# LayerNorm roots on VectorE by a cubic and a Newton step, output projections in front of the LN2 transposes, GpSimd's residual adds behind LN2

## The chip, the cores and the metric

The kernel runs on one core of one Trainium2 chip, in one launch. The metric is the device time of an execution in microseconds (us). The engines are TensorE (PE in the profile, its weight loads PEld), VectorE (DVE), ScalarE (ACT), GpSimd (POOL) and SyncE (SP, which here only issues DMAs). They run their own instruction streams and meet at semaphores.

## The reference, cut to what matters

A vision tower of depth one on 16 images of 3 x 96 x 96: 36 patches each, 576 tokens of width 256.

```python
h = patches(x) @ tok_W                      # (576, 768) @ (768, 256)

def attn(x):                                # 16 heads of 16, causal, RoPE
    qkv = layer_norm(x, g1, b1) @ Wqkv + bqkv
    q, k = rope(q), rope(k)
    x = x + softmax(q @ k.T / 4 + causal) @ v @ Wo + bo
    n = layer_norm(x, g2, b2)
    return x + gelu(n @ W1 + b1) @ W2 + b2

h = layer_norm(h + attn(h))

def ffn(x):                                 # 8 experts, the best one for each token
    e = argmax(x @ Wr + br)
    gate = softmax(x @ Wr + br)[e]
    return gate * (gelu(x @ W1[e] + b1[e]) @ W2[e] + b2[e])

h = layer_norm(h + ffn(h))
```

Every LayerNorm is (x - mean) * (variance + 1e-5) ** -0.5. This reciprocal root is what the text calls a root.

## The kernel before, in words

The 576 tokens lie in five tiles (`TILES`), four of 128 tokens and one of 64. Each engine has its own block with the order of its work written out by hand; semaphores link them. All matmuls but a few small ones are in float32.

**Embedding and LN1.** `embed` (L476) multiplies patches and weights into one bank of PSUM per tile; ScalarE copies each to `res` (L1134). VectorE takes statistics (`stats`, L843) and `normalise` (L849) makes the root and the normalised tile, for tile 0, then tiles 1 and 2 together. For tiles 3 and 4 the root is made by GpSimd (`roots(3, NT, NT)`, L1262), by the same function `inverse_root` (L330) in its longer form, and VectorE waits for it (`root_ready`) behind emptying and rotating tile 0's q and k (L910 to L913). `inverse_root` starts from an integer guess and makes three Newton steps. Each of its instructions waits for the one before (`link`). TensorE transposes the normalised tile (`transpose_tile`, L464) and ScalarE applies gain and offset on the way out of PSUM (`affine_T`, L1136).

**qkv stage.** Per tile i, TensorE runs `project_qk(i)` (L496), `project_v(i)` (L511), the transposes of LN1's tile i+2, and the transposes of the rotated q and k of tile i-2 (`turn_qk`, L520). `project_qk(i)` waits until the banks of tile i-2 are emptied. VectorE empties q and k (`empty_qk`, L869) and v (`empty_v`, L876), makes one half of the rotation in two instructions (`rotate`, L889) and masks the keys by head (`mask_keys`, L898). GpSimd makes the other half of the rotation (L1268) and adds both (L1273). v goes through a scratch in DRAM, by SP, and comes back by image.

**Softmax stage.** Images go in eight pairs. Per pair: `scores` on TensorE, maximum and difference on VectorE (`soft_in`, L925), exponential on ScalarE (`exps`), `turn_probs` (transposes of the probabilities, L574) and `values` (L587) on TensorE, ScalarE's copy between them, and the division on VectorE (`soft_out`, L935).

**Output projection and LN2.** `out_proj(i)` (L608) for a tile needs the divided pairs that cover it. `add_x2` (L941) adds the residual `mid` and takes statistics; `normalise(1, ...)` makes LN2 for tiles 0 and 1, whose root is again made by GpSimd (`roots(0, 2, NT + 2)`, L1296), and for tiles 2 to 4, whose root is VectorE's. GpSimd then adds `x2` and a bias into `res` (L1299, L1300), five tiles, each as soon as its `x2` is there (`x2_ready`); LN3 needs these sums (`hx_ready`). The up projection of the MLP (L657) takes the first two tiles for eight blocks of hidden units, then the other three; inside it stand the transposes of LN2's tiles 2, 3 and 4.

**After that.** Down projection (L673), LN3 tile by tile (L973), the router's logits with filler matmuls (`keep_busy`, L686), the ranking, the gather of tokens to experts, four fixed rounds of experts and as many spare rounds as the data ask for (two here). Each round ends in `finish` (L1091): gate, residual, a LayerNorm with one root, and an indirect DMA to the output. The last round's `finish` stands at the end of the program. Expert weights (2 MB each) come by SP: seven are issued when the last `values` is done (L395), the eighth after the up projection and all `hx_ready` (L398), the spare ones as the rounds free their places.

## Time and profile before

| | us |
|---|---|
| median of 3 runs (195.36 to 196.75) | 195.58 |
| the profiled execution | 195.3 |
| its span, first to last instruction | 193.0 |
| TensorE busy | 161.8 (84%) |
| VectorE busy | 114.3 (59%) |
| GpSimd busy | 56.4 (29%) |
| ScalarE busy | 53.2 (28%) |
| mean granted TensorE clock, of full speed | 0.947 |

Times in rows count from the span's start. A row of the timeline or of the chain gives the start, the duration and the line; "x2" is two instructions in a row, and the bracket is the idle time of the engine just before, with what ended it. A granted clock of 1.00 is the 2.4 GHz level and 0.50 the 1.2 GHz level; a value between is a mean over a stretch with both.

### The profile page before, as it was taken

Reading aid. Unit: us, or ns where it says so; the run is one execution under the profiler, and the core shown is the slowest. Engines: PE = TensorE matmul, PEld = TensorE weight load, DVE = VectorE, ACT = ScalarE, POOL = GpSimd, SP = SyncE. Lnnn points to the kernel's source line nnn. Section 1 sums busy time; section 2 is a strip of 40 time slices with the busy share of each in tenths; the row PEclk is TensorE's granted clock in tenths of the full one; section 3 lists DMA queues with packets and bytes.
Section 4 is the critical chain, followed back from the end, with each engine's and each line's share of the span. In section 5 each row is a group of like instructions: output and inputs, shape, how many; then the busy total and the mean of one; then the engine's idle time right before and its main releaser. Section 6 shows DMA issues by size and latency. Waiting matters only on the chain.

```text
span 193.0 us, 4843 instructions
## 1 busy us (share of the span) xinstructions
PE 161.8 (84%) x1958; PEld 108.1 (56%) x1958; DVE 114.3 (59%) x339; ACT 53.2 (28%) x124; POOL 56.4 (29%) x86
## 2 busy tenths in 40 slices
PE   1999959957889867899999999999999999792820
PEld 1578524525667645677788767855655555451400
DVE  0018765798699977793026876997173735715060
ACT  2003320636554313675400027033121312200000
POOL 1020386688199359500000000080302202021002
PEclk9999996999999996999999997999999999997596
DMA  5999301402500019999999900326999999996000
GB/s 169 334 416 424 158 0 58 121 27 74 98 3 5 29 44 404 428 431 431 431 428 428 431 29 5 122 74 212 397 331 396 422 428 416 419 419 245 20 7 15
DMA packets 9451, 45.03 MB, mean 233 GB/s; under 512 B 1382, under 2 KB 4457, under 8 KB 6098
## 3 DMA queue, kind: packets, MB, share of 16 engines
q1 hardware_dynamic: 8850, 43.29, 56.9%
q0 software_dynamic: 576, 1.38, 2.6%
q8 instruction: 18, 0.29, 0.6%
q14 instruction: 7, 0.06, 0.1%
HBM read 42.90 MB, written 1.97 MB: 232 GB/s over the span
## 4 chain that ended last, share of the span: by engine, by line
PE 59%; DVE 20%; DMA 9%; issue 4%; POOL 4%; ACT 2%; SPq 0%; ACTq 0%; POOLq 0%; DVEq 0%
PE bank L781 10%; PE bank L763 9%; PE bank L673 9%; DMA expert_w<-we_in 7%; PE bank L658 6%; PE bank L478 5%; PE bank L507 3%; DVE expert_w L931 2%; DVE mx L930 2%; PE bank L618 2%; DVE expert_w L859 2%; PE bank L688 2%; DVE rinv L938 2%; PE bank L472 2%; DVE scr L889 2%
## 5 line engine op out<-in xcount | busy, mean ns | idle before, releaser
L781 PE MATMUL bank<-expert_w,scr 128*32 128x256 f32 x384 | 24.8, 405 | 1.3 <-DMA expert_w<-we_in 1.3
L763 PE MATMUL bank<-expert_w,scr 128*32 128x256 f32 x384 | 22.0, 380 | 1.5 <-DMA expert_w<-we_in 1.1
L1305 POOL DMA_INDIRECT scr<-token_rows,tidi x6 | 6.2, 1034 | 53.0 <-DVE tidi L1034 52.1
L478 PE MATMUL bank<-expert_w 128*128 128x256 f32 (+1 forms) x60 | 16.4, 430 | 4.0 <-DMA expert_w<-tokw_in 4.0
L1321 POOL DMA_INDIRECT out<-res,eti x6 | 6.0, 992 | 44.6 <-DVE res L1106 44.6
L781 PEld LDWEIGHTS bank<-expert_w,scr 128*32 128x32 f32 x384 | 12.6, 117 | 11.3 <-DMA expert_w<-we_in 2.2
L1217 ACT ACTIVATE scr<-bank 128x256 f32<-128x256 f32 x24 | 9.2, 384 | 31.4 <-PE bank L763 31.4
L673 PE MATMUL bank<-w,scr 128*128 128x256 f32 (+1 forms) x80 | 17.6, 380 | 0.0
L1095 DVE SCALAR_TENSOR_TENSOR res<-bank,scr 128x256 f32<-128x256 f32 x6 | 2.9, 484 | 24.0 <-PE bank L781 24.0
L763 PEld LDWEIGHTS bank<-expert_w,scr 128*32 128x32 f32 x384 | 11.4, 110 | 10.0 <-DMA expert_w<-we_in 1.6
L658 PE MATMUL bank<-nT,expert_w 128*128 128x256 f32 (+1 forms) x64 | 16.4, 409 | 0.0
L478 PEld LDWEIGHTS bank<-expert_w 128*128 128x128 f32 (+1 forms) x60 | 11.5, 200 | 8.2 <-DMA expert_w<-tokw_in 4.0
L673 PEld LDWEIGHTS bank<-w,scr 128*128 128x128 f32 (+1 forms) x80 | 14.3, 179 | 2.9
L658 PEld LDWEIGHTS bank<-nT,expert_w 128*128 128x128 f32 x64 | 11.8, 190 | 3.5 <-ACT nT L1141 0.4
L1141 ACT ACTIVATE nT<-bank,cols 128x128 f32<-128x128 f32 (+1 forms) x20 | 7.8, 442 | 18.4 <-PE bank L472 18.4
L507 PE MATMUL bank<-expert_w,nT 128*128 128x512 f32 (+1 forms) x20 | 11.1, 685 | 1.3 <-DVE mid L876 1.3
L1283 POOL TENSOR_TENSOR expert_w<-expert_w,const 72x512 f32<-72x512 f32 x8 | 9.9, 1266 | 4.7 <-DMA expert_w<-v_scratch 4.7
L583 PE MATMUL bank<-const,expert_w 128*72 128x128 f32 x64 | 8.5, 276 | 2.7 <-ACT expert_w L1173 1.9
L1082 DVE STREAM_TRANSPOSE scr<-scr 128x256 f32<-128x256 f32 x24 | 9.0, 418 | 2.6 <-ACT scr L1217 2.6
L978 DVE TENSOR_TENSOR mid<-bank,res 128x256 f32<-128x256 f32 (+1 forms) x5 | 2.1, 419 | 13.4 <-PE bank L673 13.4
L938 DVE RECIPROCAL rinv<-bank 128x144 f32<-128x144 f32 x8 | 8.4, 1050 | 2.4 <-PE bank L604 2.4
L1200 ACT ACTIVATE scr<-bank,cols 128x256 f32<-128x256 f32 (+1 forms) x16 | 8.0, 500 | 6.6 <-PE bank L658 6.5
(155 smaller groups left out, 273.4 us busy)
## 6 DMA issues: line engine op xcount, KB each, us to landing
expert_w<-we_in SPq DMA_DIRECT2D x8, 2048.0 KB, 19.7
expert_w<-we_in SPq DMA_DIRECT2D x16, 1024.0 KB, 12.0
expert_w<-xT_in SPq DMA_DIRECT2D x6, 288.0 KB, 4.1
expert_w<-w_in SPq DMA_DIRECT2D x1, 1024.0 KB, 10.6
w<-w_in SPq DMA_DIRECT2D x1, 1024.0 KB, 12.2
const<-consts_in SPq DMA_DIRECT2D x1, 832.0 KB, 6.1
expert_w<-tokw_in SPq DMA_DIRECT2D x6, 128.0 KB, 4.3
expert_w<-wqkv_in SPq DMA_DIRECT2D x1, 768.0 KB, 8.4
```

What stands on the lines that cost most here:

```text
L478: last = pe.matmul(bank[i][0:n, 0:D], xT[:, k, t0:t0 + n], tokw[:, k, :], start=(k == 0), stop=(k == PATCH_K - 1))
L507: last = pe.matmul(bank[2 * (i % 2)][0:n, :], nT[:, k, t0:t0 + n], wqkv[:, k, 0:2 * D], start=(k == 0), stop=(k == KT - 1))
L583: last = pe.transpose(bank45[0:HG * SEQ, g * P:(g + 1) * P], prob[:, p % 2, g * HG * SEQ:(g + 1) * HG * SEQ], ident)
L658: last = pe.matmul(bank[q % 4][:, 0:h1 - h0], w1[:, k, j * P:(j + 1) * P], nT[:, k, h0:h1], start=(k == 0), stop=(k == KT - 1))
L673: last = pe.matmul(bank[(4 + i) % 8][0:n, 0:D], hidT[:, j, t0:t0 + n], w2[:, j, :], start=(j == 0), stop=(j == FT - 1))
L763: last = pe.matmul(bank[s][g * SL:(g + 1) * SL, 0:FG], xeT[:, r % 2, k, s * SL:(s + 1) * SL], w1_of(e, g, k), start=False, stop=(k == KT - 1))
L781: last = pe.matmul(y[s * SL:(s + 1) * SL, 0:D], ehT[:, r % 2, s, j * SL:(j + 1) * SL], w2_of(place(r, s), j), start=False, stop=(j == FT - 1))
L938: link(v.reciprocal(rinv[:, p % 2, :], b[:, KT * PW:2 * KT * PW]))
L1082: v.transpose(ehT[:, r % 2, s, :], eh[:, s, :]).then_inc(ehT_ready[s], 1)
L1200: a.activation(hidT[:, j, h0:h1], bank[q % 4][:, 0:h1 - h0], ACT.Gelu, bias=cols[:, 4 * KT + j:4 * KT + j + 1]).then_inc(hid_ready, 1)
L1217: a.activation(eh[:, s, :], bank[s][:, 0:FG], ACT.Gelu).then_inc(eh_ready[s], 1)
L1283: g.tensor_tensor(vb[0:R, 2 * p:2 * p + 2, :, :].rearrange("p i g c -> p i (g c)"), vrep[0:R, 2 * p:2 * p + 2, :], vm, ALU.mult)\
```

## The change

- `inverse_root` makes one cubic step and one Newton step in place of three Newton steps, in 7 instructions for one tile (8 before) and in 9 for several (11 before). The constants are scaled for it.
- GpSimd makes no roots any more. VectorE makes those of LN1's tiles 3 and 4 right behind their statistics, ahead of emptying tile 0's q and k, and those of LN2's tiles 0 and 1.
- TensorE's order around the output projection is now: values of pair 6, probability transposes of pair 7, projection 0, values of pair 7, projections 1 to 4, then the LN2 transposes of tiles 0 and 1. VectorE does the residual add of tile 0 ahead of the last division and that of tile 1 behind it.
- GpSimd waits for all five tiles of LN2 before its residual adds.

```diff
@@ -301,7 +301,6 @@
         onehot_ready = sem("onehot_ready")
         rank_mm = sem("rank_mm")
         stat_ready = sem("stat_ready")
-        root_ready = sem("root_ready")
         permb_ready = sem("permb_ready")
         tid_mm = sem("tid_mm")
         tid_ready = sem("tid_ready")
@@ -327,24 +326,22 @@
 
         block = ctx.enter_context(nc.Block())
 
-        def inverse_root(eng, link, vh, y, a, b, var, fused=True):
-
-
-
-            link(eng.tensor_scalar(vh, var, EPS, -0.5, ALU.add, ALU.mult))
+        def inverse_root(eng, link, vh, y, a, b, var):
+            def square_times(out):
+                if y.shape[1] == 1:
+                    link(eng.scalar_tensor_tensor(out=out, in0=y, scalar=y, in1=vh, op0=ALU.mult, op1=ALU.mult))
+                else:
+                    link(eng.tensor_tensor(a, y, y, ALU.mult))
+                    link(eng.tensor_tensor(out, a, vh, ALU.mult))
+
+            link(eng.tensor_scalar(vh, var, EPS, -0.5 / 3.375 ** 2, ALU.add, ALU.mult))
             link(eng.tensor_scalar(y.bitcast(I32), vh.bitcast(I32), -0.5, float(0x5F3759DF - 0x40400000),
                                    ALU.mult, ALU.add))
-            for _ in range(3):
-                if fused and y.shape[1] == 1:
-                    link(eng.scalar_tensor_tensor(out=b, in0=y, scalar=y, in1=vh, op0=ALU.mult, op1=ALU.mult))
-                else:
-                    link(eng.tensor_tensor(a, y, y, ALU.mult))
-                    link(eng.tensor_tensor(b, a, vh, ALU.mult))
-                if fused:
-                    link(eng.scalar_tensor_tensor(out=y, in0=b, scalar=1.5, in1=y, op0=ALU.add, op1=ALU.mult))
-                else:
-                    link(eng.tensor_scalar(b, b, 1.5, None, ALU.add))
-                    link(eng.tensor_tensor(y, b, y, ALU.mult))
+            square_times(b)
+            link(eng.scalar_tensor_tensor(out=a, in0=b, scalar=5.0 / 3.0, in1=b, op0=ALU.add, op1=ALU.mult))
+            link(eng.scalar_tensor_tensor(out=y, in0=a, scalar=1.25, in1=y, op0=ALU.add, op1=ALU.mult))
+            square_times(b)
+            link(eng.scalar_tensor_tensor(out=y, in0=b, scalar=2.0 / 3.0, in1=y, op0=ALU.add, op1=ALU.mult))
 
         def rounds_in_use(eng):
             eng.wait_ge(meta_ready, 2)
@@ -631,17 +628,15 @@
                     scores(p)
                 turn_probs(p - 1)
                 values(p - 2)
+            values(PAIRS - 2)
+            turn_probs(PAIRS - 1)
             out_proj(0)
-            out_proj(1)
-            turn_probs(PAIRS - 1)
-            values(PAIRS - 2)
-            out_proj(2)
             values(PAIRS - 1)
+            for i in range(1, NT):
+                out_proj(i)
+            pe.wait_ge(oT_ready, PAIRS)
             transpose_tile(1, 0)
-            out_proj(3)
-            pe.wait_ge(oT_ready, PAIRS)
             transpose_tile(1, 1)
-            out_proj(4)
 
             for s, (h0, h1) in enumerate(PARTS):
                 pe.wait_ge(nT_ready[1], -(-h1 // P))
@@ -846,14 +841,11 @@
                 link(v.bn_stats(bst[0:n, i, :], src[0:n, i, :]))
                 v.bn_aggr(mv[0:n, i, :], bst[0:n, i, :]).then_inc(stat_ready, 1)
 
-            def normalise(l, src, lo, hi, by_pool=0):
-
-                if by_pool:
-                    v.wait_ge(root_ready, by_pool)
-                else:
-                    v.wait_ge(stat_ready, seen[0])
-                    vh, y, a, b = (nw[:, j, lo:hi] for j in range(4))
-                    inverse_root(v, link, vh, y, a, b, mv[:, lo:hi, 1])
+            def normalise(l, src, lo, hi):
+
+                v.wait_ge(stat_ready, seen[0])
+                vh, y, a, b = (nw[:, j, lo:hi] for j in range(4))
+                inverse_root(v, link, vh, y, a, b, mv[:, lo:hi, 1])
                 for i in range(lo, hi):
                     n = TILES[i][1]
                     v.tensor_scalar(nrm[l][0:n, i, 0:D], src[0:n, i, :], mv[0:n, i, 0:1], nw[0:n, 1, i:i + 1],
@@ -903,18 +895,13 @@
                 for i in range(lo, hi):
                     v.wait_ge(res_ready, i + 1)
                     stats(res, i)
-                if lo < 3:
-                    normalise(0, res, lo, hi)
+                normalise(0, res, lo, hi)
             v.wait_ge(const_in, 32)
             for i in range(NT):
                 empty_qk(i)
-                if i == 0:
-                    rotate(i)
-                    normalise(0, res, 3, NT, by_pool=1)
                 if i < NT - 1:
                     empty_v(i)
-                if i > 0:
-                    rotate(i)
+                rotate(i)
                 if i >= 2:
                     mask_keys(i - 2)
             empty_v(NT - 1)
@@ -952,12 +939,12 @@
             for p in range(1, PAIRS + 2):
                 if p < PAIRS:
                     soft_in(p)
-                if p == PAIRS:
+                if p == PAIRS + 1:
                     add_x2(0)
-                    add_x2(1)
                 if p >= 2:
                     soft_out(p - 2)
-            normalise(1, x2, 0, 2, by_pool=2)
+            add_x2(1)
+            normalise(1, x2, 0, 2)
             for i in range(2, NT):
                 add_x2(i)
             normalise(1, x2, 2, NT)
@@ -1251,15 +1238,6 @@
                 ins.then_inc(pl, 1)
                 g.wait_ge(pl, count[0])
 
-            def roots(lo, hi, stats):
-
-                g.wait_ge(stat_ready, stats)
-                vh, y, a, b = (nw[:, j, lo:hi] for j in range(4))
-                inverse_root(g, link, vh, y, a, b, mv[:, lo:hi, 1], fused=False)
-                g.sem_inc(root_ready, 1)
-
-
-            roots(3, NT, NT)
             for i, (t0, n) in enumerate(TILES):
                 g.wait_ge(qk_ready, i + 1)
                 if i >= 2:
@@ -1293,9 +1271,9 @@
             g.tensor_scalar(mine[:, 0:RF * P].rearrange("p (s n) -> p s n", n=SL),
                             cst("owner").rearrange("p (s o) -> p s o", o=1).broadcast_to((P, FIXED, SL)),
                             cst("part"), None, ALU.is_equal).then_inc(mine_ready, 1)
-            roots(0, 2, NT + 2)
+            g.wait_ge(nrm_ready[1], NT)
+            g.wait_ge(x2_ready, NT)
             for i, (t0, n) in enumerate(TILES):
-                g.wait_ge(x2_ready, i + 1)
                 link(g.tensor_tensor(res[0:n, i, :], res[0:n, i, :], x2[0:n, i, :], ALU.add))
                 g.tensor_tensor(res[0:n, i, :], res[0:n, i, :], rows[0:n, 4 * D:5 * D], ALU.add).then_inc(hx_ready, 1)
 
```

## Rows read from the trace of the kernel before

**Rows 1.** The page's chain that ended last, shares of the span by engine

```profile
PE 59%; DVE 20%; DMA 9%; issue 4%; POOL 4%; ACT 2%; SPq 0%; ACTq 0%; POOLq 0%; DVEq 0%
```

**Rows 2.** Windows: us, busy (x instructions) by engine, TensorE's granted clock, DMA share, GB/s

```profile
29.40:33.00 3.60, 3.60 (x6) 1.68 (x7) 1.47 (x5) 0.00 (x0) 3.01 (x2) 0.56 0.24 77
...
73.50:77.00 3.50, 3.43 (x10) 2.42 (x11) 2.69 (x8) 1.38 (x4) 3.34 (x5) 0.51 1.02 431
```

**Rows 3.** The chain of waits in LN1: start, us, engine, tile, line

```profile
21.89 0.20 POOL nw L334
...
26.05 2.85 DVE expert_w L859 x2
```

**Rows 4.** Timeline, first LN and qkv stage: start, us, engine, line, instruction [idle before]

```profile
17.83 0.17 DVE L334 TENSOR_SCALAR nw<-mv 128x2 f32<-128x2 f32 x1
...
20.00 0.73 DVE L859 TENSOR_SCALAR expert_w<-res,mv,nw 128x256 f32<-128x256 f32 x2
...
23.45 0.76 DVE L889 TENSOR_TENSOR scr<-scr,const 128x256 f32<-128x256 f32 x2
...
27.61 0.44 PE L472 MATMUL bank<-const,expert_w 128*128 128x128 f32 x2 [1.32 <-DVE expert_w L859]
...
29.38 3.54 PE L507 MATMUL bank<-expert_w,nT 128*128 128x512 f32 x4 [1.33 <-DVE mid L876]
...
37.60 1.83 DVE L889 TENSOR_TENSOR scr<-scr,const 128x256 f32<-128x256 f32 x2
...
42.45 0.67 DVE L898 TENSOR_TENSOR expert_w<-bank,const 128x512 f32<-128x512 f32 x1
...
43.27 0.63 PE L530 MATMUL bank<-const,scr 128*128 128x128 f32 x4 [1.46 <-DVE expert_w L898]
```

**Rows 5.** Groups by line: busy us, mean ns | idle before, releaser

```profile
L869 DVE TENSOR_TENSOR scr<-bank,rows 128x512 f32<-128x512 f32 (+1 forms) x5 | 3.4, 683 | 3.9 <-PE bank L507 3.9
...
L876 DVE TENSOR_TENSOR mid<-bank,rows 128x256 f32<-128x256 f32 (+1 forms) x5 | 2.1, 413 | 0.3 <-PE bank L516 0.3
...
L898 DVE TENSOR_TENSOR expert_w<-bank,const 128x512 f32<-128x512 f32 (+1 forms) x5 | 3.1, 627 | 0.5 <-PE bank L530 0.5
...
L1273 POOL TENSOR_TENSOR scr<-scr 128x512 f32<-128x512 f32 (+1 forms) x5 | 6.3, 1266 | 1.1 <-DVE scr L889 0.9
```

**Rows 6.** Timeline, last softmax pairs and LN2

```profile
65.10 1.05 DVE L938 RECIPROCAL rinv<-bank 128x144 f32<-128x144 f32 x1
...
66.42 0.42 DVE L946 TENSOR_TENSOR expert_w<-bank,mid 128x256 f32<-128x256 f32 x1
...
67.44 0.41 DVE L946 TENSOR_TENSOR expert_w<-bank,mid 128x256 f32<-128x256 f32 x1
...
73.57 0.69 PE L472 MATMUL bank<-const,pay 128*128 128x128 f32 x2 [3.09 <-DVE pay L859]
...
74.29 0.81 ACT L1141 ACTIVATE nT<-bank,cols 128x128 f32<-128x128 f32 x2 [5.49 <-PE bank L472]
...
77.62 3.72 PE L658 MATMUL bank<-nT,expert_w 128*128 128x256 f32 x16
...
78.84 0.54 DVE L334 TENSOR_SCALAR nw<-mv 128x3 f32<-128x3 f32 x1
...
82.27 0.44 PE L472 MATMUL bank<-const,pay 128*128 128x128 f32 x2 [0.92 <-DVE pay L859]
```

**Rows 7.** GpSimd's residual adds (group by line), and LN3's first sum (timeline)

```profile
L1299 POOL TENSOR_TENSOR res<-res,expert_w 128x256 f32<-128x256 f32 (+1 forms) x5 | 3.7, 734 | 0.2 <-POOL nw L347 0.2
...
98.95 0.42 DVE L978 TENSOR_TENSOR mid<-bank,res 128x256 f32<-128x256 f32 x1 [10.60 <-PE bank L673]
```

**Rows 8.** Timeline, a filler matmul of LN3's stage, and the last block's root

```profile
115.88 0.68 PE L688 MATMUL bank<-const 128*128 128x256 f32 x2
...
186.34 0.22 DVE L339 SCALAR_TENSOR_TENSOR est<-est 128x1 f32<-128x1 f32 x1
...
186.78 0.22 DVE L339 SCALAR_TENSOR_TENSOR est<-est 128x1 f32<-128x1 f32 x1
```

## The prediction

> **What bounds the kernel now.** I read the shares of the chain that ended last first, then its pieces in order of time, then the engines' timeline around the LayerNorms, and the windows for the granted clock. The chain is a chain of dependences on one core: 59% of it is TensorE, 20% VectorE, only 9% a DMA [rows 1]. So a microsecond saved in an early stage reaches the end if the next engine on the chain was waiting for just that. Two places show TensorE waiting for a LayerNorm. In the first, the roots of tiles 3 and 4 run on GpSimd from 21.89, 14 small instructions, and the two normalisations behind them start only at 26.05 and take 2.85 [rows 3]. TensorE idles 1.32 in front of the transposes of tile 3 and 1.33 in front of the projection of tile 2, and that projection then takes 3.54 [rows 4], because the granted clock in 29.4 to 33.0 is 0.56, mostly the 1.2 GHz level [rows 2]. In the second, the transpose of LN2's tile 0 waits 3.09 and that of tile 2 waits 0.92 [rows 6]; the clock in 73.5 to 77.0 is 0.51 [rows 2].
>
> **Edit 1, fewer steps in each root.** A root over several tiles had 11 linked instructions on VectorE and now has 9. The row pair 17.83 and 20.00 gives 2.17 for 11 [rows 4], so 0.197 each and 1.77 for nine. A root over one tile had 8 and has 7: one pair of steps, 0.44 from one L339 to the next [rows 8], goes, and one plain step of about 0.20 comes: minus 0.24. The last block of tokens has its root on the very end of the chain, so 0.24 is gained there. The last tile of LN3 gains nothing certain: a filler matmul (L688) holds TensorE from 115.88 to 116.56 [rows 8], about when the normalised tile comes now. I put both at 0.3, bounds 0.2 and 0.5. All other roots of this kind lie beside matmuls and count nothing.
>
> **Edit 2, LN1's roots of tiles 3 and 4 on VectorE (term A).** Statistics of tile 4 end near 21.8, just before GpSimd's first root instruction [rows 3]. Nine steps give 21.8 + 1.77 = 23.6, and two normalisations beside an idle GpSimd take about as long as the pair at 20.00, 0.73 [rows 4]: 24.3. The price is that emptying tile 0's q and k (0.68, L869 [rows 5]) starts near 24.2 and no longer while the root runs elsewhere. Nobody waits for it: TensorE's next use of that bank is the projection of tile 2, which it can now reach near 26.7 (its idle began at 27.61 - 1.32 = 26.3, and the transposes of tile 3 take 0.44 [rows 4]). Both stalls go, 1.32 + 1.33 = 2.65, and with them the cause of the slow projection, 3.54 against an estimated 1.8 at the full 2.4 GHz (half of it), so 1.7. That is 4.3 off TensorE.
>
> What is late next is VectorE. From 24.2 it must do five emptyings of q and k, four of v, three maskings and five rotations before the last pair of transposes of the stage, with GpSimd running two 1.27 additions or products per tile beside it. The first three kinds sum to 5 x 0.68 + 4 x 0.41 + 3 x 0.63 = 6.9 [rows 5]. A rotation took 0.76 at 23.45 and 1.83 at 37.60, where GpSimd's instruction ran through it [rows 4]. If all five take 1.83, VectorE ends at 24.2 + 6.9 + 9.2 = 40.3, with some half microsecond of waits 40.8; before, the third masking ended at 42.45 + 0.67 = 43.1 [rows 4]. So A is 2.3 at the least by this count. If all take 0.76, VectorE would be done by 34.9, and TensorE sets the pace: from 26.7 three tiles of 1.8 for q and k and 0.9 for v (four 128x256 matmuls, a quarter of 3.72 at L658 [rows 6]), three groups of transposes of 0.63 and 0.4 for tile 4's, 37.2, with small waits 37.5, where the last group began at 43.27 [rows 4]: A is 5.7. VectorE and GpSimd now both run nearly without a pause, so I put four of the five at the long time: A = 2.3 + (5.7 - 2.3)/5 = 3.0.
> The Trainium skill ("SBUF — State Buffer", Who interferes with whom) says that a VectorE instruction with two SBUF inputs and a GpSimd instruction that reads SBUF shut each other out for the whole instruction. The rotation's 1.83 agrees with it; taken strictly, it makes all five long, A = 2.3 and the whole 0.7 worse.
>
> The softmax stage behind it runs from one dependence to the next and shifts as a whole; the v scratch transfers start at the v emptyings and shift with them.
>
> **Edit 3, LN2 (term B).** Working in the old times. The old order put output projections 0 and 1 before the last probability transposes, and projections 3 and 4 between and behind LN2's transposes. Now VectorE, from 65.10, does three divisions (soft_out of pairs 5, 6, 7; 65.10 to 66.42 is 1.32 each), two residual adds with statistics (66.42 to 67.44 is 1.02 each) [rows 6], nine root steps and one normalisation of 0.37 (half of the pair at 20.00 [rows 4]): 65.10 + 3.96 + 2.04 + 1.77 + 0.37 = 73.2, plus an estimated 0.3 for the wait on projection 0, 73.5. So the transpose of tile 0 comes no earlier than the 73.57 of before: GpSimd's slow root was hidden partly behind the last divisions. But all five projections are done by then, tile 1's transpose follows at 74.0, ScalarE's affine passes of the two tiles, 0.81 each [rows 6], end near 75.8, and the up projection starts there instead of at 77.62: 1.75 gained. Meanwhile VectorE does the last three tiles, 74.0 + 3 x 1.02 + 1.77 + 0.37 = 79.2. GpSimd is silent there now; before, its residual adds ran then and a step of 128x3 took 0.54 at 78.84 instead of about 0.17 [rows 6]. TensorE reaches tile 2's transpose after four up projections (3.72 from 77.62 [rows 6]), at 79.6, and finds it ready; before it waited until 82.27. B = 2.7; I take 2.5, for one more hop between engines. From below: if the up projections start no earlier, the wait of 0.92 ahead of tile 2 still goes, 0.9; a loss would need VectorE's sum to grow past 73.57, and it has no added instruction beyond the nine steps counted. From above 2.8, as then the matmuls bound it.
>
> **GpSimd's residual adds behind LN2.** Ten instructions of 0.73 (L1299, and L1300 alike) [rows 7] from about 80.0, when the last normalisation is done, beside VectorE's bias splitting. If that holds GpSimd off so that each takes twice as long, they end at 94.6. The first sum that uses them came at 98.95 [rows 7], now about 96.4, and it needs only the first tile: hidden. If that cover were gone, the price would be what a tile's add runs past its sum, under 1. On SP's queue the last expert's load waits for all five tiles and the end of the up projection; it is wanted only in the expert stage, behind the filler matmul of 115.88 [rows 8]. The seven loads ahead of it start when the last values matmul is done, which now runs before projections 1 to 4.
>
> **Sum.** 3.0 + 2.5 + 0.3 = 5.8. The profiled execution took 195.3 (span 193.0 and 2.3 around it), so 189.5; it lies 0.3 below the median of the runs shown, within their spread. The expert stage starts earlier by the same amount, and its spare loads are issued from TensorE's progress, so they shift along.
>
> **Rivals.** *The clock falls in LN2 (R1).* Projections 3 and 4 wait for the last division, at about 65.10 + 3.96 + 1.02 + 0.3 = 70.4, and take an estimated 0.93 each (a quarter of 3.72). So TensorE idles from about 72.3 to 73.5 and, two pairs of transposes later, from 74.4 to 75.8. Two idles of 1.3 around one pair of transposes came before the slow projection at 29.38 [rows 2, 4]. For it: the pattern is nearly the same. Against it: two microseconds of projections run right ahead of it. The up projections would run at 1.2 GHz for as long as in 29.4 to 33.0, losing 1.7: 191.2.
> The Trainium skill ("TensorE: Matmul & The Clock Gate", HAM oscillation) tells of this falling back after idle gaps, and the windows agree with 0.56 and 0.51; it would favour R1.
>
> *The rotations stay short (R2).* A near 5, as at 23.45 where VectorE was not held: 187.4. Against it: at 25.2 GpSimd's first product has already begun when the first rotation is issued.
>
> *VectorE becomes the bound of the qkv stage (R3, slower).* Each rotation is two instructions. If every one of the ten waits a whole GpSimd instruction of 1.27, VectorE needs 24.2 + 6.9 + 3.8 + 12.7 = 47.6, against 43.1: 4.5 lost, less B and the roots 2.8, so 197.0. It turns slower than before when nine of the ten wait so. For it: emptying q and k is pushed back 1.4 by the roots. Against it: GpSimd's addition cannot start until both halves are done, so the second half meets only the product.
>
> *The first term is small (R4).* A = 0.5: TensorE's stall moves from the projection of tile 2 to that of tile 4, the clock falls there instead: 192.0.
>
> **How the numbers follow.** Forecast 0.52, R1 0.18, R2 0.12, R4 0.10, R3 0.06, and 0.02 that root and order changes leave the time as it is. A measurement of this kernel tells about 1% (2 us). Faster by over 1% (below 193.6) holds for all but R3 and the last: 0.9, less a little for unseen mishaps of R4's kind, 0.88; same 0.06; slower 0.06. The range reaches from R2 past R4: 187.0 to 192.4.
>
> **What would show it.** Right: no GpSimd root; normalisations 3 and 4 near 24; the projections of tiles 2 and 3 back to back at clock 1.0; rotations mostly near 1.8; scores starting near 41; the first up projection about 4.7 earlier and no wait ahead of tile 2's LN2 transpose; VectorE's small steps of LN2 near 0.17; the second to last stage shifted as a whole. Wrong: TensorE still waiting for VectorE between the projections of tiles 2 and 4, a clock of 0.5 in the up projections, or a later sum of LN3 waiting for GpSimd.

## The result, and the profile after

The changed kernel takes 187.56 us (median of 4 runs, 186.85 to 188.06), the kernel before in the same comparison 195.47 (4 runs, 195.33 to 196.75): ratio 0.9579, interval 0.9528 to 0.9630. The forecast was 189.5, in a range of 187.0 to 192.4. The profiled execution took 186.85, its span 184.6. The page of the changed kernel begins with the span; below are the granted clock in 40 slices and the shares of the chain that ended last:

```profile
span 184.6 us, 4816 instructions
...
PEclk9999999999999999999999996999999999997596
...
PE 60%; DVE 21%; DMA 9%; issue 5%; ACT 3%; POOL 1%; SPq 0%; ACTq 0%; POOLq 0%; DVEq 0%
```

The chain has the shape of before [rows 1]: dependences on one core. The clock shows no fall any more around LN1 and LN2; one is left in slice 25 of the 40 and some in the last rounds.

The span is 8.4 shorter. Differences of starts in the two timelines say where:

| stretch | before | after | gained |
|---|---|---|---|
| span's start to the first LN1 statistics | 13.78 | 13.36 | 0.42 |
| from there to the first softmax maximum (term A) | 30.93 | 27.06 | 3.87 |
| from there to the LN2 transpose of tile 2 (term B) | 37.56 | 34.54 | 3.02 |
| from there to the first expert matmul | 44.19 | 44.03 | 0.16 |
| from there to the last but one pair of issues of spare expert weights (156.81 and 149.34) | 30.35 | 30.35 | 0 |
| from there to the `finish` of the last block (184.70 and 176.59) | 27.89 | 27.25 | 0.64 |
| from there to the end | 8.30 | 8.01 | 0.29 |

A, B and the last row are the change's: 7.2. The 0.16 is not shown to be: a second execution of the same program (a_again, below) had 43.72 in that stretch, against 44.03. The first row is not the change's work (it lay between 13.26 and 14.35 in the profiles of all kernels below). The 0.64 comes from a shorter wait for the last weights; in the kernels below that leave the last rounds alone this stretch lay between 27.09 and 28.82, so it is not shown to be the change's either. Two of the four executions of e4 and of e9 (below) were in a slower state with a lower clock, so nothing is concluded from the medians or ratios of these two.

**The qkv stage of after**, timeline (start, duration, engine, line; the bracket is the idle time before and what ended it). It answers to [rows 3] and [rows 4]:

```profile
21.21 0.17 DVE L337 TENSOR_SCALAR nw<-mv 128x2 f32<-128x2 f32 x1
...
22.99 0.73 DVE L851 TENSOR_SCALAR expert_w<-res,mv,nw 128x256 f32<-128x256 f32 x2
...
23.11 1.88 PE L504 MATMUL bank<-expert_w,nT 128*128 128x512 f32 x4
...
23.64 0.68 DVE L861 TENSOR_TENSOR scr<-bank,rows 128x512 f32<-128x512 f32 x1
...
24.41 2.05 POOL L1246 TENSOR_TENSOR scr<-scr,const 128x512 f32<-128x512 f32 x1 [9.72 <-DVE scr L861]
24.57 0.74 DVE L881 TENSOR_TENSOR scr<-scr,const 128x256 f32<-128x256 f32 x2
...
25.91 1.88 PE L504 MATMUL bank<-expert_w,nT 128*128 128x512 f32 x4
...
26.23 1.91 DVE L881 TENSOR_TENSOR scr<-scr,const 128x256 f32<-128x256 f32 x2
...
29.04 1.93 DVE L881 TENSOR_TENSOR scr<-scr,const 128x256 f32<-128x256 f32 x2
...
32.47 2.66 DVE L881 TENSOR_TENSOR scr<-scr,const 128x256 f32<-128x256 f32 x2
...
36.36 1.86 DVE L881 TENSOR_TENSOR scr<-scr,const 64x256 f32<-64x256 f32 x2
...
38.16 0.67 DVE L890 TENSOR_TENSOR expert_w<-bank,const 128x512 f32<-128x512 f32 x1
...
38.98 0.63 PE L527 MATMUL bank<-const,scr 128*128 128x128 f32 x4 [1.46 <-DVE expert_w L890]
```

The root of tiles 3 and 4 runs on VectorE from 21.21, its two normalisations from 22.99 in 0.73 instead of 2.85 [rows 3]. The projections of q and k (L504) of tiles 1 and 2 start 2.8 apart and take 1.88 each, where that of tile 2 took 3.54 [rows 4]. At the end TensorE waits for a masking as it did before (1.46 at 38.98, and 1.46 at 43.27 [rows 4]): VectorE still sets the end of the stage.

**LN2 of after**, timeline, answering to [rows 6] and [rows 7]:

```profile
67.06 0.17 DVE L337 TENSOR_SCALAR nw<-mv 128x2 f32<-128x2 f32 x1
...
68.84 0.74 DVE L851 TENSOR_SCALAR pay<-expert_w,mv,nw 128x256 f32<-128x256 f32 x2
...
69.40 0.67 PE L469 MATMUL bank<-const,pay 128*128 128x128 f32 x4 [1.12 <-DVE pay L851]
...
71.40 3.72 PE L653 MATMUL bank<-nT,expert_w 128*128 128x256 f32 x16 [1.33 <-ACT nT L1128]
...
74.96 0.38 PE L469 MATMUL bank<-const,pay 128*128 128x128 f32 x2
...
75.52 1.24 POOL L1277 TENSOR_TENSOR res<-res,expert_w 128x256 f32<-128x256 f32 x1 [14.07 <-DVE pay L851]
...
86.22 0.72 POOL L1278 TENSOR_TENSOR res<-res,rows 64x256 f32<-64x256 f32 x1
...
91.59 0.42 DVE L965 TENSOR_TENSOR mid<-bank,res 128x256 f32<-128x256 f32 x1 [9.00 <-PE bank L668]
```

TensorE waits 1.12 instead of 3.09 for the first transposes and makes both pairs at once; the up projections start 2.00 after them instead of 4.05; tile 2's transpose (74.96) has no wait where 0.92 stood. GpSimd's additions run from 75.52 to 86.94, and the first sum that needs one comes at 91.59.

### The profile page after: what moved, and what is told of

It is laid out like the page before. It is cut to its first block, busy times and chain, and to the rows that moved or that the text cites. A ratio compares the mean times of both kernels' runs of the same rounds, so it can differ in the third digit from the quotient of the medians.

```text
span 184.6 us, 4816 instructions
## 1 busy us (share of the span) xinstructions
PE 158.1 (86%) x1958; PEld 107.5 (58%) x1958; DVE 114.8 (62%) x341; ACT 52.9 (29%) x124; POOL 55.0 (30%) x58
## 4 chain that ended last, share of the span: by engine, by line
PE 60%; DVE 21%; DMA 9%; issue 5%; ACT 3%; POOL 1%; SPq 0%; ACTq 0%; POOLq 0%; DVEq 0%
PE bank L776 11%; PE bank L758 9%; PE bank L668 9%; PE bank L653 9%; PE bank L475 9%; DMA expert_w<-we_in 7%; DVE rinv L925 3%; DVE scr L881 3%; DVE expert_w L918 3%; DVE mx L917 3%; PE bank L683 2%; PE bank L725 2%; DVE scr L861 2%; DMA expert_w<-tokw_in 2%; PE bank L734 2%
## 5 line engine op out<-in xcount | busy, mean ns | idle before, releaser
L776 PEld LDWEIGHTS bank<-expert_w,scr 128*32 128x32 f32 x384 | 13.8, 117 | 10.5 <-issue 2.3
L758 PEld LDWEIGHTS bank<-expert_w,scr 128*32 128x32 f32 x384 | 11.4, 110 | 9.5 <-DMA expert_w<-we_in 1.1
L1246 POOL TENSOR_TENSOR scr<-scr,const 128x512 f32<-128x512 f32 (+1 forms) x5 | 7.7, 1540 | 9.8 <-DVE scr L861 9.7
L841 DVE BATCH_NORM_STATS2 bst<-res 128x6 f32<-128x256 f32 (+1 forms) x5 | 2.1, 423 | 12.7 <-ACT res L1121 12.6
```

What stands on the lines that cost most here:

```text
L758: last = pe.matmul(bank[s][g * SL:(g + 1) * SL, 0:FG], xeT[:, r % 2, k, s * SL:(s + 1) * SL], w1_of(e, g, k), start=False, stop=(k == KT - 1))
L776: last = pe.matmul(y[s * SL:(s + 1) * SL, 0:D], ehT[:, r % 2, s, j * SL:(j + 1) * SL], w2_of(place(r, s), j), start=False, stop=(j == FT - 1))
L1246: g.tensor_tensor(ropec[0:n, i % 2, :].rearrange("p (h c) -> p h c", c=HD), qk[0:n, i % 2, :].rearrange("p (h c) -> p h c", c=HD), cs, ALU ...
```

## The experiments

The comparisons ran on several chips, each against its own runs of the kernel before. "qkv" is term A's stretch, "LN2" term B's, "up" the duration of the first 16 matmuls of the up projection, "exp" the stretch from the first expert matmul to the last but one pair of issues of spare weights; these four are of the profiled execution.

| run | median (range) | before | ratio, interval | qkv | LN2 | up | exp | span |
|---|---|---|---|---|---|---|---|---|
| before | | 195.47 | | 30.93 | 37.56 | 3.72 | 30.35 | 193.0 |
| after | 187.56 (186.85-188.06) | 195.47 | 0.958, 0.953-0.963 | 27.06 | 34.54 | 3.72 | 30.35 | 184.6 |
| e1_roots | 195.32 (193.06-196.04) | 195.19 | 1.004, 0.998-1.009 | 30.73 | 37.16 | 3.72 | 31.95 | 193.5 |
| e2_ln1 | 191.58 (189.50-191.82) | 195.19 | 0.982, 0.972-0.992 | 27.03 | 37.17 | 3.81 | 32.03 | 189.6 |
| e5_old_order | 191.61 (189.82-191.99) | 195.19 | 0.983, 0.974-0.993 | 27.05 | 37.05 | 3.72 | 32.04 | 189.2 |
| e4_adds_early | 191.33 (188.58-191.95) | 195.19 | - | 27.04 | 36.79 | 5.41 | 31.97 | 188.8 |
| a_again | 188.24 (187.16-189.93) | 194.53 | 0.967, 0.958-0.976 | 27.04 | 34.54 | 3.72 | 31.76 | 186.7 |
| e6_mask_first | 190.49 (189.39-191.59) | 194.53 | 0.977, 0.972-0.983 | 26.16 | 38.42 | 5.41 | 31.82 | 189.4 |
| e7_fill | 189.05 (188.81-189.84) | 194.53 | 0.973, 0.968-0.978 | 27.04 | 34.49 | 3.72 | 30.36 | 186.5 |
| e9_mask_fill | 191.13 (187.87-192.15) | 194.53 | 0.984, 0.977-0.992 | 26.15 | 36.55 | 3.72 | 30.35 | 185.5 |
| e12_adds_fill | 189.57 (188.43-191.28) | 194.53 | 0.977, 0.966-0.988 | 27.05 | 36.12 | 3.72 | 30.35 | 186.4 |
| e13_old_fill | 188.84 (188.13-190.85) | 194.53 | 0.976, 0.964-0.987 | 27.05 | 35.94 | 3.72 | 30.50 | 186.9 |
| e10_tail | 189.35 (188.45-190.46) | 194.53 | 0.979, 0.972-0.986 | 27.04 | 34.54 | 3.72 | 30.36 | 186.2 |
| e11_tail_ln2 | 189.28 (188.72-190.62) | 194.53 | 0.977, 0.968-0.986 | 27.05 | 34.48 | 3.72 | 30.35 | 187.6 |

No run has a lower median or ratio than the changed kernel; the gains expected of e6, e7, e9, e10 and e11 did not come.

**e1_roots: the shorter root alone.** The kernel before, with the new root wherever VectorE makes one; GpSimd keeps its three Newton steps.

```diff
-        def inverse_root(eng, link, vh, y, a, b, var, fused=True):
+        def inverse_root(eng, link, vh, y, a, b, var):
...
+        def newton_root(eng, link, vh, y, a, b, var, fused=True):
...
-                inverse_root(g, link, vh, y, a, b, mv[:, lo:hi, 1], fused=False)
+                newton_root(g, link, vh, y, a, b, mv[:, lo:hi, 1], fused=False)
```

> The kernel before with VectorE's roots shortened alone; GpSimd keeps its roots with three Newton steps. Theory: short roots are on the path in two places only, the last block (0.24) and LN2's tiles 2 to 4 (two steps of 0.197, out of the 0.92 that TensorE waits there), so 0.65 under the kernel before: ratio 0.997. Rival, every root counts (0.2 to 0.4 in each of LN1, LN2, LN3 and the end): 1.4 under, ratio 0.993.

Ratio 1.004 over 10 runs: no difference that can be measured. The profile does show three pieces: the qkv stretch is 0.20 shorter (TensorE waits 1.04 instead of 1.32 for the normalisation of tile 3), the wait ahead of tile 2's LN2 transpose is 0.51 instead of 0.92 (timeline of e1_roots, below), and the stretch from the last `finish` to the end is 8.05 instead of 8.30.

```profile
82.24 0.44 PE L489 MATMUL bank<-const,pay 128*128 128x128 f32 x2 [0.51 <-DVE pay L876]
```

These make 0.86, a ratio of 0.9956, outside the interval: the times of whole executions do not bear the pieces out. The profiled run lost 1.60 in "exp"; what that is, a_again shows.

**e2_ln1: e1 and the roots of LN1's tiles 3 and 4 on VectorE.**

```diff
-                if lo < 3:
-                    normalise(0, res, lo, hi)
+                normalise(0, res, lo, hi)
...
-                if i == 0:
-                    rotate(i)
-                    normalise(0, res, 3, NT, by_pool=1)
                 if i < NT - 1:
                     empty_v(i)
-                if i > 0:
-                    rotate(i)
+                rotate(i)
...
-            roots(3, NT, NT)
...
```

> As e1, and LN1's root of tiles 3 and 4 on VectorE behind its statistics, with tile 0's q and k emptied after it. LN2 stays as before. Theory: both stalls and the slow projection of the qkv stage go and VectorE, held by four long rotations, sets its end: the last group of transposes starts 3.9 earlier than in the kernel before, so 4.5 under it in all with the short roots, ratio 0.977. Rival, the size written in the prediction (3.0): 3.6 under, ratio 0.982. If the stall had mattered less than the profile says: under 2, ratio over 0.99.

The qkv stretch is 3.70 shorter than in e1 and equal to that of after (27.03 and 27.06): term A is this edit, but for the 0.20 of e1. The ratio 0.982 is the rival's, and its interval holds the theory's 0.977 too; the stretch, 3.90 shorter than before, speaks for the theory.

**e5_old_order and e4_adds_early: one half of the LN2 edit undone at a time.** e5 is the changed kernel with the old order of TensorE and of the residual adds on VectorE; GpSimd's additions stay behind LN2. e4 has the new order, with GpSimd's additions as early as each tile allows.

```diff
-            values(PAIRS - 2)
-            turn_probs(PAIRS - 1)
             out_proj(0)
+            out_proj(1)
+            turn_probs(PAIRS - 1)
+            values(PAIRS - 2)
+            out_proj(2)
             values(PAIRS - 1)
-            for i in range(1, NT):
-                out_proj(i)
-            pe.wait_ge(oT_ready, PAIRS)
             transpose_tile(1, 0)
+            out_proj(3)
+            pe.wait_ge(oT_ready, PAIRS)
             transpose_tile(1, 1)
+            out_proj(4)
...
```

```diff
-            g.wait_ge(nrm_ready[1], NT)
-            g.wait_ge(x2_ready, NT)
             for i, (t0, n) in enumerate(TILES):
+                g.wait_ge(x2_ready, i + 1)
```

> The changed kernel with the old order of TensorE and of the two residual adds around the output projections. Theory: VectorE's sum of work to the first LN2 transpose is the same, so that transpose comes within 0.3 of the changed kernel's; but projections 3 and 4 now stand between the transposes and the up projection starts 0.6 later, and 1.3 more if the clock falls in the idle stretch of 3 us: 0.6 to 1.9 over the changed kernel. Rival, the order is free and only the roots and adds brought LN2's gain: within 0.3 of the changed kernel.

> The changed kernel with GpSimd's residual adds as soon as each tile's sum is there, in place of behind LN2. Theory: an add of 0.73 runs into the root of tiles 0 and 1 and holds a step of it, so the up projection starts 0.5 to 0.8 later; 0.7 over the changed kernel, and single root steps of 0.5 to 0.8 in the trace. Rival, the port does not matter here: no step over 0.25, same time.

Timeline and window of e5 (window columns: stretch, its length, busy time and count of PE, PEld, DVE, ACT and POOL, granted clock, DMA share, GB/s):

```profile
70.41 0.54 PE L469 MATMUL bank<-const,pay 128*128 128x128 f32 x2 [3.62 <-DVE pay L853]
70.73 1.92 PE L615 MATMUL bank<-wo,nT 128*128 128x256 f32 x4
...
74.50 3.72 PE L655 MATMUL bank<-nT,expert_w 128*128 128x256 f32 x16
```

```profile
70.40:74.50 4.10, 4.09 (x12) 2.53 (x12) 2.25 (x7) 2.17 (x5) 0.00 (x0) 0.58 1.00 428
```

Timeline of e4:

```profile
67.46 0.73 POOL L1277 TENSOR_TENSOR res<-res,rows 128x256 f32<-128x256 f32 x1
67.50 0.71 DVE L338 TENSOR_SCALAR nw<-nw 128x2 int32<-128x2 int32 x1
...
72.18 5.41 PE L653 MATMUL bank<-nT,expert_w 128*128 128x256 f32 x16 [1.33 <-ACT nT L1128]
...
73.73 0.71 POOL L1276 TENSOR_TENSOR res<-res,expert_w 64x256 f32<-64x256 f32 x1
73.83 0.65 DVE L338 TENSOR_SCALAR nw<-nw 128x3 int32<-128x3 int32 x1
```

In e5 TensorE idles 3.62 ahead of the first LN2 transpose, and the projection behind it takes 1.92 for four matmuls; the mean clock from 70.40 to 74.50 is 0.58. In e4 a step of the root that starts just behind an instruction of GpSimd ends with it: 67.50 + 0.71 and 67.46 + 0.73, 73.83 + 0.65 and 73.73 + 0.71 are each the same moment within 0.04. Unheld, such a step takes 0.16 or 0.17.
The Trainium skill ("SBUF — State Buffer", Who interferes with whom) says that, where a VectorE instruction needs the pair of ports that it shares with GpSimd, whichever of the two issues first has the pair for its whole instruction and the other fully blocks; these pairs agree, down to steps of two or three elements a partition. One pair in the qkv stage of after does not: GpSimd's product starts at 24.41 and VectorE's rotation at 24.57, and it is the product that is long (2.05, the next one 1.45), not the rotation (0.74).

With e2, which has neither half (and still has LN2's first root on GpSimd), and after, which has both, the LN2 stretch makes a table of two by two: neither 37.17, order alone (e4) 36.79, late additions alone (e5) 37.05, both 34.54. Each alone brings 0.4 or 0.1, both together 2.6; e12 and e13 show how much of that is the clock. What the move of that root to VectorE brings by itself was not tested. The medians of e2 and e5 (191.58 and 191.61, on one chip) lie above those of the changed kernel on others (187.56, and 188.24 in a_again).

**a_again: the changed kernel once more**, unedited, on the chip of the next three.

> The changed kernel once more, on the chip of the next three. Theory: what differs between its runs is the granted clock in stretches behind idle TensorE (the up projection's start, the first expert round, the last round), each worth up to 1.7; the stretch from LN1's first statistics to the first softmax maximum is 27.06 again within 0.1, and from there to the first LN2 transpose 28.98 within 0.1. Rival, the 8.4 of the first profile are all the change's: the same span again, 184.6 within 0.5.

The qkv and LN2 stretches agree with after (27.04 and 34.54); "exp" is 31.76, not 30.35. Timeline, window and clock in 40 slices of a_again:

```profile
119.58 5.01 PE L758 MATMUL bank<-expert_w,scr 128*32 128x256 f32 x64
```

```profile
119.50:123.50 4.00, 4.00 (x52) 1.91 (x54) 3.76 (x16) 0.77 (x2) 3.08 (x4) 0.64 0.29 80
```

```profile
PEclk9999999999999999999999999789999999997596
```

Timeline and window of after:

```profile
118.99 3.63 PE L758 MATMUL bank<-expert_w,scr 128*32 128x256 f32 x64
```

```profile
119.50:123.50 4.00, 4.00 (x78) 2.02 (x70) 3.88 (x14) 1.59 (x5) 3.10 (x3) 1.00 0.39 105
```

The first 64 expert matmuls ran partly at 1.2 GHz in one execution and at 2.4 GHz in the other, of the same program. In after the clock fell too, but earlier: slice 25 lies ahead of the first expert matmul, and that stretch is 0.31 longer (44.03 against 43.72); a_again has the fall in slices 26 and 27. So profiles of single executions differ by 1.4 in "exp" with no edit behind it (by 1.5 to 1.7 in e1, e2, e4, e5 and e6, whose edits lie elsewhere); stretches are to be compared, not spans. Such a fall is in all nine profiles of kernels without fillers at LN2, ahead of the first expert matmul (before, after, e10) or in the first expert round (the others), and in none of the five with fillers there (e7, e9, e11, e12, e13). Why is open.

**e6_mask_first, e7_fill and e9_mask_fill: VectorE's order in the qkv stage, and matmuls that fill the gaps of LN2.** e6 masks before it rotates; e7 puts two throw-away matmuls on each side of the LN2 transposes of tiles 0 and 1; e9 does both.

```diff
-                rotate(i)
                 if i >= 2:
                     mask_keys(i - 2)
+                rotate(i)
```

```diff
...
+            keep_busy(2)
             transpose_tile(1, 0)
             transpose_tile(1, 1)
+            keep_busy(2)
...
```

> The changed kernel with each key masking ahead of VectorE's rotation in place of behind it. Theory: VectorE's order with GpSimd's lock now bounds the qkv stage, since TensorE waits 1.5 twice for a masking that stands behind a long rotation; the maskings come 1.5 to 2.5 earlier and the stretch from LN1's first statistics to the first maximum falls from 27.06 to about 25.0: 2.0 under the changed kernel. Rival, the stage is bound by the sum of VectorE's work or by GpSimd: under 0.5.

> The changed kernel with two filler matmuls (0.5 each) ahead of LN2's first transposes and two behind them. Theory: they lie in the idle 1.1 and 1.3, so the up projection starts within 0.2 of before, and its first 16 matmuls always take 3.7, never the 5.4 of the run with early adds: 0 to 0.8 under the median of the changed kernel. Rival, the fillers delay the transposes and bring nothing: 0.5 over.

> Both: maskings ahead of the rotations, and the fillers. Theory: 2.0 to 2.8 under the changed kernel, near 185. Rival, a shorter qkv stage only meets a transfer of v or of weights: as the fillers alone.

Timeline of e6, then its windows, then those of after for the same time:

```profile
37.70 0.66 PE L527 MATMUL bank<-const,scr 128*128 128x128 f32 x4 [1.04 <-POOL scr L1251]
...
40.79 0.46 PE L527 MATMUL bank<-const,scr 64*128 64x64 f32 x4 [1.09 <-POOL scr L1251]
...
71.37 0.67 PE L469 MATMUL bank<-const,pay 128*128 128x128 f32 x4 [1.12 <-DVE pay L851]
...
73.38 5.41 PE L653 MATMUL bank<-nT,expert_w 128*128 128x256 f32 x16 [1.33 <-ACT nT L1128]
```

```profile
44.00:47.00 3.00, 2.17 (x12) 1.48 (x9) 0.93 (x2) 0.88 (x2) 0.43 (x1) 0.50 0.84 181
47.00:50.50 3.50, 3.50 (x75) 2.56 (x74) 1.91 (x3) 1.22 (x2) 2.31 (x2) 0.55 0.04 8
```

```profile
44.00:47.00 3.00, 2.17 (x64) 1.64 (x66) 1.18 (x3) 1.78 (x4) 0.00 (x0) 1.00 0.80 196
47.00:50.50 3.50, 3.05 (x96) 2.28 (x92) 3.43 (x5) 1.80 (x3) 1.37 (x2) 1.00 0.16 39
...
68.50:72.00 3.50, 1.27 (x7) 0.95 (x8) 3.26 (x12) 2.13 (x5) 0.00 (x0) 1.00 1.01 431
```

With the maskings first, TensorE waits for GpSimd's addition instead (1.04 and 1.09), so the stage gains only 0.90. In the first softmax pairs the clock is 0.50 and 0.55 where after had 1.00; up to the LN2 transposes this takes 31.17 instead of 28.98. And in LN2 the same two gaps as in after, 1.12 and 1.33, are followed by 5.41 for the 16 up matmuls, not 3.72. e7's fillers leave the stretch as it is (34.49) and the median no better (189.05, a_again 188.24): "exp" is 30.36, but from there to the last `finish` it takes 28.82, where a_again took 27.37. In e9 they keep the 3.72, but the loss in the softmax stays (30.95).

**e12_adds_fill and e13_old_fill: what of e4 and e5 is the clock?** e12 is e4 with fillers around the LN2 transposes, e13 is e5 with fillers in front of the first.

```diff
...
+            keep_busy(3)
             transpose_tile(1, 0)
             transpose_tile(1, 1)
+            keep_busy(2)
...
```

```diff
...
             values(PAIRS - 1)
+            pe.wait_ge(oT_ready, PAIRS)
+            keep_busy(6)
             transpose_tile(1, 0)
...
```

> GpSimd's residual adds early again, with fillers around LN2's first transposes so that the clock stays. Theory: the early adds cost by themselves one held step, 0.56 up to the first transpose, and the other 1.7 of that run was the clock: from the first maximum to tile 2's transpose 35.1 to 35.7 (changed kernel 34.54, early adds without fillers 36.79). Rival, the held steps of the root of tiles 2 to 4 (0.42, 0.65, 0.57 there) count too: over 36.

> The old order around the output projections again, with fillers in the idle stretch ahead of the first LN2 transpose. Theory: without the fall of the clock the old order costs the projections between the transposes, 1.0 to 1.4, and the earlier statistics 0.4: from the first maximum to tile 2's transpose 35.4 to 36.2 (changed kernel 34.54, old order without fillers 37.05). Rival, the order alone is worth nothing and all of the 2.5 was the clock: under 35.

The clock is at 1.00 through LN2 in both; the window that was at 0.58 in e5, in e12 and then in e13:

```profile
70.40:74.50 4.10, 3.61 (x17) 2.83 (x18) 3.82 (x13) 3.26 (x6) 3.18 (x5) 1.00 1.01 432
```

```profile
70.40:74.50 4.10, 4.10 (x21) 3.05 (x20) 3.08 (x11) 3.37 (x6) 0.00 (x0) 1.00 1.00 428
```

Timeline of e12:

```profile
77.17 0.44 PE L469 MATMUL bank<-const,pay 128*128 128x128 f32 x2 [0.93 <-DVE pay L853]
```

LN2 is 36.12, as the rival had it: early additions cost 1.58 against after at a full clock, through held steps in both roots, the second of which TensorE now waits 0.93 for. In e4 this wait was hidden under the slow matmuls, so the clock added only 0.67 there. e13 gives 35.94: the old order costs at most 1.40 at a full clock, and the clock at least 1.11 of e5's 2.51. "At most", because the fillers ran over: the first transpose came 29.98 after the first maximum, against 29.40 in e5. So, seen from after and with the clock held, undoing one half costs 1.58 and the other at most 1.40, and undoing both costs 2.63 (e2, where the clock fell too, to 0.50 from 72 to 74): the whole is about the sum of the halves. That each looked worth 0.4 or less by itself came in good part of the clock, which cost 0.67 in e4 and at least 1.11 in e5. A kernel with neither half and the clock held was not run.

**e10_tail and e11_tail_ln2: fillers in front of the last down projection**, to have it at a full clock when its weights come (e11 with e7's fillers too).

```diff
                     with pe.If(n_rounds > r - 2):
+                        if r == NR - 1:
+                            keep_busy(10)
                         down(r - 2)
```

> The changed kernel with ten filler matmuls (0.43 each at full clock) ahead of the last round's down projection, where TensorE waits for the last weights. Theory: the wait stays (the weights set it), the clock does not fall in it, and the 58 matmuls behind it take about 3.3 in place of 5.7: 2.3 under the changed kernel. Rival, the last weights' arrival and not the clock sets the end, or the fillers overrun it: under 0.5.

> The changed kernel with the fillers of the last round and those of LN2. Theory: 2.3 to 3.0 under the changed kernel, and LN2's part differs less from run to run. Rival, the fillers of LN2 cost what they save: as the last round's alone.

The end of after, timeline, then that of e10:

```profile
168.08 0.36 PE L768 MATMUL bank<-biasb,mine 128*32 128x256 bf16 x4 [2.68 <-issue]
...
170.75 5.73 PE L776 MATMUL bank<-expert_w,scr 128*32 128x256 f32 x58 [1.25 <-DMA expert_w<-we_in]
...
177.85 0.15 DVE L337 TENSOR_SCALAR est<-est 128x1 f32<-128x1 f32 x1
...
179.32 0.16 DVE L1091 SCALAR_TENSOR_TENSOR eti<-scr,est 128x1 int32<-128x1 f32 x1
```

```profile
168.04 6.26 PE L683 MATMUL bank<-const 128*128 128x256 f32 x20 [2.84 <-issue]
...
174.35 3.63 PE L776 MATMUL bank<-expert_w,scr 128*32 128x256 f32 x64
```

The fillers (ten in the program, twenty in the trace) start where the projection started in after (168.04 and 168.08) and run until 174.3, at a mean clock of 0.73, 3.5 later than after had its weights (170.75); the projection then takes 3.63 instead of 5.73, but from 174.35. Ten were too many at either clock: twelve such records took 2.86 at a clock of 1.00 in e13, so twenty would take an estimated 4.8 and end at 172.8. The stretch from the last but one pair of weight issues to the last `finish` is 28.55 instead of 27.25 (up to 28.82 in kernels without these fillers), and 30.05 in e11. A shorter filler was not tried.

## Why the prediction was right, and where its sizes were off

*The root.* Nine steps, 1.77 by the prediction, take 22.99 - 21.21 = 1.78, and the same in LN2 (67.06 to 68.84). The last block's goes from 1.72 (185.96 to 187.68 in before, below) to 1.47 (177.85 to 179.32): 0.25, put at 0.24. Right; by itself too small to be measured (e1). That the other roots count nothing was not quite so: e1 shows 0.20 in LN1's stretch.

```profile
185.96 0.15 DVE L334 TENSOR_SCALAR est<-est 128x1 f32<-128x1 f32 x1
...
187.68 0.16 DVE L1104 SCALAR_TENSOR_TENSOR eti<-scr,est 128x1 int32<-128x1 f32 x1
```

*Term A, put at 3.0, measured 3.87 (3.70 from e1 to e2).* The mechanism is the forecast's: no GpSimd root, projections back to back, one short rotation and four long ones. Rival R2 gave 187.4, almost the time measured, but that is chance, as its mechanism did not occur: the five rotations sum to 9.10, against 9.2 if all were long. Nor did the argument against R2 hold for the first rotation, which was short (0.74) although GpSimd's product had begun before it (24.41). The step that was mis-sized is the bound "A is 2.3 at the least". It had VectorE take 6.9 + 9.2 + 0.5 = 16.6 from the first emptying to the end of the third masking; it took 38.16 + 0.67 - 23.64 = 15.19. The half microsecond of waits is not there, since no VectorE row of that stretch has one. And the durations of its rows sum to 16.2, 1.0 more than the time they take, as each row begins some 0.07 before the one ahead of it ends (24.57 + 0.74 is past 25.24). So the lower end stood too low, and the step from there by a fifth toward TensorE's 5.7 was not needed.

*Term B, worked out as 2.7 and taken as 2.5, measured 3.02.* The first transposes come no earlier against the softmax (28.98 instead of 28.86), as put. The up projections start 2.00 behind them instead of 4.05, so 1.93 earlier, not 1.75 (the prediction's own times, 77.62 and 75.8, differ by 1.82); ScalarE's four affine halves take 1.50 together, less than the two passes of 0.81 that the sum had. The path from there to tile 2 is 1.09 shorter, not 0.92. The hop deducted to come to 2.5 was not there, and 3.02 lies above the 2.8 that was the bound from above. What the prediction did not see: it priced the silence of GpSimd through the held steps of the second root alone, where e4 and e12 show the first root held too, and it put no clock on the order, where e13 puts at least 1.11 on it.

*GpSimd's additions hidden.* They end at 86.94, the first sum comes at 91.59. Right, with 4.6 to spare.

*R1, the clock falls in LN2.* Not in after, a_again or e10, although TensorE was busy for only 1.27 of the 3.5 us from 68.50 and had the gaps that R1 named. In e4 and e6 it did fall, at a price of 1.69 for the 16 matmuls; R1 had 1.7.
The Trainium skill ("TensorE: Matmul & The Clock Gate", HAM oscillation) puts such falls down to idle gaps; here the gaps 1.12 and 1.33 stand in a run that kept the clock (after) and in one that lost it (e6), so the gaps alone do not tell.

*R3, VectorE bounds the qkv stage.* It does set the end (1.46 at 38.98), but the rotations took 9.10, not the 12.7 that R3 needed. *R4* fell with the projections at 1.88.

*The sum.* 5.8 was put; the stretches that are the change's make 7.2; the medians give 7.9 in one comparison and 6.3 in the other (a_again). Of the 1.6 between these two, 0.68 lies in the changed kernel and 0.94 in the kernel before, on two chips; executions of one program on one chip lie farther apart (187.16 to 189.93 in a_again). The mechanism was the forecast's, and both A and B were put too low.

## What to carry to other kernels

Where an engine runs without a pause, count its time by the starts of its rows, not by the sum of their durations: here the sum was 1.0 too long in 16. Try the halves of an edit in a table of two by two before one is dropped, and read the clock beside it: here each half seemed to bring 0.4 or less and both 2.6, while with the clock held undoing one cost 1.58 and undoing the other at most 1.40. And a move on a saturated stage shows its price on the next engine in line: with the maskings first the stage gained 0.9, as TensorE then waited for GpSimd, and behind it the clock fell in both kernels that had it: from the first maximum to the LN2 transposes they took 2.2 (e6) and 2.0 (e9) longer than after.

## What the runs showed of the hardware that was not expected

- The granted clock differs between executions of the same program at the same gaps. 64 expert matmuls took 3.63 or 5.01 in the changed kernel, and the 16 up matmuls 3.72 or 5.41 behind the same two gaps in after and e6. What decides it was not found; all five profiles with fillers at LN2 kept the clock from there to the last rounds, and none of the nine without did.
- VectorE steps of two or three elements a partition, 0.16 or 0.17 alone, last 0.42 to 0.72 in e4 and e12 when GpSimd has started just before, until it ends.
- Filler matmuls placed to bring the clock up ran partly at the low level themselves (20 records in 6.26 at a mean of 0.73) and ended 3.5 later than after had its weights (e10); the 2.84 ahead of them, put down to "issue", stands in after too (2.68).
